# Row maxima of a 16-head attention: kept on chip and added by small matrix products, with shorter lags

## What was changed

The row maximum is written negated and in f16 straight into mcol, and the split into two parts is gone. One transpose a batch puts the 16 heads on 16 partitions, and ScalarE copies them to SBUF (mT). The second product no longer reads the maxima from q_st: for each head a product of a one-hot row (a column of the identity, broadcast) with mT adds them in PSUM. The four DMAs a batch are gone, and so the issue order on SP changes. A batch's second scores follow one round after its first, its product with V two and three rounds after, its normalisation three and its residual four; GpSimd does both halves of the subtraction for 14 batches in place of 12, and three of its four additions of the bias to x move into the loop. The projections of the last two chunks all stand in the first round. The expert weights are issued in a row, ahead of the batch loop's end.

```diff
-            def send_max(b):
-                sp.wait_ge(mT_ev, b + 1)
...
-                for i in range(4):
-                    sp.dma_start(q_st[SLOT * i + 3 * DH:SLOT * i + 3 * DH + 2, :, i, b * T:(b + 1) * T],
-                                 mT[2 * i:2 * i + 2, b % 2]).then_inc(m_ready[b % 4], 16)
-            for c in range(2):
+            for c in range(NC):
                 write_k(c)
                 write_q(c)
                 read_k(c)
...
-            for b in range(NB):
-                send_max(b)
...
+            for e in range(NE):
+                sp.dma_start(experts[:, e, 0:W_B2], wexp[e, :, 0:W_B2]).then_inc(ld_exp, 16)
+                sp.dma_start(experts[:, e, WCOPY:WCOL], wexp[e, :, W_B2:]).then_inc(ld_exp, 16)
...
-        DRAIN = NB - PV_LAG
+        DRAIN = NB - 2
...
 # GpSimd, in the loop over batches, after lo_part(b, 0) and lo_part(b, 1)
+                if b in (2, 4, 6):
+                    add_gbias(b // 2)
...
 # ScalarE
+            for c in range(2, NC):
+                k_hi_part(c)
+                v_hi_part(c)
+                ev_xnT(c)
+                q_hi_part(c)
+            for i in range(1, NB):
+                ev_mT(i - 1)
+                exps(i - 1, 0)
+                exps(i - 1, 1)
+                if i >= 3:
+                    ev_attnT(i - 3)
...
 # VectorE
             def rowmax(b, g):
...
-                dve.tensor_reduce(mx[:, b % 2, 4 * g:4 * g + 4], bankA[g % 2][:].rearrange("p (i s) -> p i s", i=4),
-                                  axis=AX.X, op=ALU.max).then_inc(max_done, 1)
-            def max_parts(b, n):
...
-                    dve.tensor_scalar(c[:, :, :, 0], m, -1.0, None, ALU.mult).then_inc(m_hi, 1)
...
-                    dve.scalar_tensor_tensor(c[:, :, :, 1], m, -1.0, c[:, :, :, 0], ALU.mult, ALU.subtract).then_inc(m_lo, 1)
+                dve.tensor_reduce(mcol[:, b % 2, 4 * g:4 * g + 4], bankA[g % 2][:].rearrange("p (i s) -> p i s", i=4),
+                                  axis=AX.X, op=ALU.max, negate=True).then_inc(max_done, 1)
...
             for i in range(NB):
...
                 rowmax(i, 0)
...
                 rowmax(i, 1)
...
+                if i >= 3:
+                    invert(i - 3)
+                if i >= 4:
+                    residual(i - 4)
+                if i >= 3:
+                    normalise(i - 3)
                 rowmax(i, 2)
...
 # TensorE
+            def scores_T(b, g):
...
                 pe.matmul(bankC_[g].rearrange("p (i t) -> p i t", i=4), k_st[:, g, b * T:(b + 1) * T],
-                          q_st[:, g, :, b * T:(b + 1) * T], start=True, stop=True).then_inc(s2_mm, 1)
+                          q_st[:, g, :, b * T:(b + 1) * T], start=True, stop=True)
+
+            def shift(b, g):
+                pe.wait_ge(mT_ev, b + 1)
+                for i in range(4):
+                    own_row = ident_h[0:NH, 4 * g + i:4 * g + i + 1].to_broadcast([NH, 128])
+                    ins = pe.matmul(bankC_[g][:, i * T:(i + 1) * T], own_row, mT[:, b % 2, :], start=False, stop=True,
+                                    skip_group_check=True)
+                ins.then_inc(s2_mm, 1)
...
+            for i in range(1, NB):
+                max_T(i - 1)
+                scores(i, 1)
+                scores_T(i - 1, 0)
+                scores_T(i - 1, 1)
+                if i >= 3:
+                    times_v(i - 3, 2)
+                    times_v(i - 3, 3)
+                shift(i - 1, 0)
+                shift(i - 1, 1)
+                scores(i, 2)
+                if i >= 4:
+                    times_wo(i - 4)
+                scores_T(i - 1, 2)
+                scores_T(i - 1, 3)
+                shift(i - 1, 2)
+                shift(i - 1, 3)
+                scores(i, 3)
                 if i >= 2:
+                    times_v(i - 2, 0)
+                if i >= 3:
+                    attn_T(i - 3)
+                if i >= 2:
+                    times_v(i - 2, 1)
                 if i + 1 < NB:
                     scores(i + 1, 0)
```

More of the change, by code:

```diff
@@ L121, in program @@
         gbias = sb("gbias", [128, D])
-        mx = sb("mx", [128, 2, NH])
-        mcol = sb("mcol", [128, 2, 32], F16)
-        mT = sb("mT", [8, 2, NG, T], F16)
+        mcol = sb("mcol", [128, 2, NH], F16)
+        mT = sb("mT", [NH, 2, T], F16)
         prob = sb("prob", [128, 2, NH * T])
@@ L209, in program @@
             sem(n) for n in ("tg_done", "b2g_done", "bias_mm", "gbias_done", "xb_done"))
-        s1_mm, max_done, m_hi, m_lo, mT_mm, mT_ev = (
-            sem(n) for n in ("s1_mm", "max_done", "m_hi", "m_lo", "mT_mm", "mT_ev"))
-        m_ready = [sem(f"m_ready{n}") for n in range(4)]
+        s1_mm, max_done, mT_mm, mT_ev = (sem(n) for n in ("s1_mm", "max_done", "mT_mm", "mT_ev"))
         s2_mm, exp_done, lo_pool, lo_dve, pv_mm = (
@@ L233, in program @@
         xbank, kbank, vbank, qbank = bankU, *bankC_[0:3]
-        S2_LAG = 3
-        PV_LAG = 4
-        OUT_LAG = 5
-        DRAIN = NB - PV_LAG
+        DRAIN = NB - 2
         NORM2_ROUND = 13
@@ L331, in read_q @@
                                  q_dram[:, i, :, :, TOKS[c]].rearrange("g d n t -> (d n) g t")).then_inc(q_ready[c], 16)
-            def send_max(b):
-                sp.wait_ge(mT_ev, b + 1)
-                if b >= 4:
-                    sp.wait_ge(m_ready[b % 4], 64 * (b // 4))
-                for i in range(4):
-                    sp.dma_start(q_st[SLOT * i + 3 * DH:SLOT * i + 3 * DH + 2, :, i, b * T:(b + 1) * T],
-                                 mT[2 * i:2 * i + 2, b % 2]).then_inc(m_ready[b % 4], 16)
-            for c in range(2):
+            for c in range(NC):
                 write_k(c)
@@ L446, in _, with add_gbias @@
             pool.wait_ge(xn_pool, NB - CB)
-            for c in range(NC):
+            def add_gbias(c):
                 pool.tensor_tensor(x_sb[:, c * CB:(c + 1) * CB, :], x_sb[:, c * CB:(c + 1) * CB, :],
                                    gbias[:].unsqueeze(1).to_broadcast([128, CB, D]), ALU.add).then_inc(xb_done, 1)
+            add_gbias(0)
             def lo_part(b, n):
@@ L581, in ev_mT @@
                 if b >= 2:
-                    act.wait_ge(m_ready[(b - 2) % 4], 64 * ((b - 2) // 4 + 1))
-                act.activation(mT[:, b % 2].rearrange("p g t -> p (g t)"), max_bank(b)[0:8, 0:256].bitcast(F16), ACT.Copy).then_inc(mT_ev, 1)
+                    act.wait_ge(s2_mm, 4 * (b - 1))
+                act.activation(mT[:, b % 2, :], max_bank(b)[0:NH, 0:T // 2].bitcast(F16), ACT.Copy).then_inc(mT_ev, 1)
             def ev_attnT(b):
@@ L633, in _ @@
             ev_mT(NB - 1)
[L634 to L648, removed]
+            exps(NB - 1, 0)
+            exps(NB - 1, 1)
+            norm2(0, range(6, 2 * CB))
+            ev_x2T(0)
+            ev_attnT(NB - 3)
+            std_x2(2, 3)
+            ev_x2T(1)
+            ev_attnT(NB - 2)
+            norm2(1, range(2 * CB, 3 * CB))
             ev_attnT(NB - 1)
@@ L745, in rowmax @@
                 if b >= 2 and g == 0:
-                    dve.wait_ge(m_lo, b - 1)
-                dve.tensor_reduce(mx[:, b % 2, 4 * g:4 * g + 4], bankA[g % 2][:].rearrange("p (i s) -> p i s", i=4),
-                                  axis=AX.X, op=ALU.max).then_inc(max_done, 1)
-            def max_parts(b, n):
[L752 to L757, removed]
-                    dve.tensor_scalar(c[:, :, :, 0], m, -1.0, None, ALU.mult).then_inc(m_hi, 1)
-                else:
-                    dve.wait_ge(m_hi, b + 1)
-                    dve.scalar_tensor_tensor(c[:, :, :, 1], m, -1.0, c[:, :, :, 0], ALU.mult, ALU.subtract).then_inc(m_lo, 1)
+                    dve.wait_ge(mT_mm, b - 1)
+                dve.tensor_reduce(mcol[:, b % 2, 4 * g:4 * g + 4], bankA[g % 2][:].rearrange("p (i s) -> p i s", i=4),
+                                  axis=AX.X, op=ALU.max, negate=True).then_inc(max_done, 1)
             def lo_part(b):
@@ L850, in _ @@
             for i in range(NB):
[L851 to L855, removed]
-                rowmax(i, 0)
[L857 to L862, removed]
-                rowmax(i, 1)
-                if out_b >= 1:
-                    residual(out_b - 1)
-                rowmax(i, 2)
[L867 to L870, removed]
+                rowmax(i, 0)
+                rowmax(i, 1)
+                if i == 0:
+                    k_lo_part(2)
+                if i >= 3:
[4 more added lines that the diff above has]
+                    normalise(i - 3)
+                rowmax(i, 2)
+                if i == 0:
+                    v_lo_part(2)
+                    q_lo_part(2)
+                if i >= 4:
+                    stats_x2(i - 4)
                 if i == NORM2_ROUND + 1:
@@ L873, in _ @@
                 rowmax(i, 3)
[L874 to L897, removed]
+                if i == 0:
+                    k_lo_part(3)
+                    v_lo_part(3)
+                    q_lo_part(3)
+                if i >= 4:
+                    aggr_x2(i - 4)
```

(153 more changed lines are left out.)

## What the kernel has to compute

```python
def attention(q, k, v):                       # (16, 128, 128) each, H = 16, DH = 8
    wq, wk, wv = ((t @ w.T + b).reshape(16, 128, H, DH) for ...)
    scores = einsum('bthd,bshd->bhts', wq, wk) / sqrt(8)
    probs = softmax(scores, axis=-1)
    return einsum('bhts,bshd->bthd', probs, wv).reshape(16, 128, 128) @ wo_w.T + wo_b

def ffn(x):
    top1 = argmax(x @ gate_w.T + gate_b, axis=-1)
    # each token: relu(x @ w1[e].T + b1[e]) @ w2[e].T + b2[e] for its own e = top1

x = x + tanh(g_xattn) * attention(layernorm(x), ctx, ctx)
x = x + tanh(g_ffn) * ffn(layernorm(x))
```

## Baseline

| | before |
|---|---|
| time, median of 3 runs (lowest to highest) | 202.26 us (201.1 to 202.49) |
| the profiled execution's own time | 201.88 us |
| its span in the profile | 200.0 us |
| PE busy | 155.9 us (78%) |
| DVE busy | 129.4 us (65%) |
| ACT busy | 87.8 us (44%) |
| POOL busy | 122.8 us (61%) |
| largest share of the chain that ended last | POOL prob_lo L457, 16% |

### Its profile

One profiled execution on the slowest core, in us unless ns is written; L12 is line 12 of the kernel. 1 busy time (PEld: TensorE's weight loads), 2 busy tenths in 40 slices (PEclk: granted clock), 3 DMA queues, 4 the chain that ended last, 5 costly groups with the idle time before them and its releaser, 6 DMA issues.

```text
span 200.0 us, 5366 instructions
## 1 busy us (share of the span) xinstructions
PE 155.9 (78%) x1812; PEld 118.7 (59%) x1812; DVE 129.4 (65%) x361; ACT 87.8 (44%) x173; POOL 122.8 (61%) x123
## 2 busy tenths in 40 slices
PE   7466298677888888888769989881968898989950
PEld 2145165335666666666538777650448898979940
DVE  7585259999799999999775795771011434444530
ACT  0445334357166666557987952300022433534410
POOL 7079994067477788888564628777010757667770
PEclk9997579999699999999988996999696999999995
DMA  5955972044332323333233702338485756759310
GB/s 177 263 197 183 234 236 60 8 124 132 87 85 86 107 84 110 110 111 114 103 107 111 228 15 83 110 110 304 142 284 169 250 183 205 262 164 297 133 41 13
DMA packets 22860, 29.09 MB, mean 145 GB/s; under 512 B 3086, under 2 KB 16784, under 8 KB 22816
## 3 DMA queue, kind: packets, MB, share of 16 engines
q1 hardware_dynamic: 20848, 24.97, 39.7%
q0 software_dynamic: 1408, 3.22, 4.6%
q10 hardware_dynamic: 576, 0.54, 0.8%
HBM read 14.42 MB, written 8.36 MB: 114 GB/s over the span
## 4 chain that ended last, share of the span: by engine, by line
PE 28%; POOL 22%; issue 20%; DVE 10%; DMA 9%; SPq 5%; ACT 3%; POOLq 1%; DVEq 0%
POOL prob_lo L457 16%; PE bankC L1247 6%; POOL out L492 4%; DMA x_sb<-in_x 3%; PE bankA L974 3%; PE bankX L1258 3%; PE bankU L1258 3%; DMA ctx_sb<-in_ctxT 3%; SPq L340 2%; DMA q_stack<-q_part 2%; PE bankC L1050 2%; POOL q_st L486 2%; PE bankX L1100 1%; PE bankC L1003 1%; PE bankC L974 1%
## 5 line engine op out<-in xcount | busy, mean ns | idle before, releaser
L457 POOL TENSOR_TENSOR prob_lo<-prob 128x1024 f16<-128x1024 f32 x28 | 52.6, 1893 | 29.9 <-ACT prob L577 29.9
L747 DVE TENSOR_REDUCE mx<-bankA 128x4 f32<-128x512 f32 x64 | 42.3, 672 | 7.4 <-PE bankA L1034 7.2
L1034 PE MATMUL bankA<-k_st,q_st 128*128 128x128 f16 x256 | 25.2, 227 | 10.4 <-DVE mx L747 6.9
L577 ACT ACTIVATE prob<-bankC 128x1024 f32<-128x1024 f32 x32 | 31.5, 1023 | 2.8 <-PE bankC L1050 2.7
L1034 PEld LDWEIGHTS bankA<-k_st,q_st 128*128 128x128 f16 x256 | 17.9, 101 | 22.7 <-DVE mx L747 15.1
L945 DVE TENSOR_SCALAR q_st<-bankC,q_st 128x128 f32<-128x128 f32 x40 | 12.2, 347 | 28.4 <-PE bankC L1247 28.4
L1066 PE MATMUL bankU<-v_sb,prob 128*128 128x9 f16 x256 | 23.4, 168 | 3.9 <-DVE attn L785 1.6
L1066 PEld LDWEIGHTS bankU<-v_sb,prob 128*128 128x128 bf16 x256 | 21.0, 98 | 6.2 <-issue 4.1
L492 POOL DMA_INDIRECT out<-q_st x20 | 19.8, 990 | 6.5 <-issue 6.5
L1068 PE MATMUL bankU<-v_sb,prob_lo 128*128 128x9 f16 x256 | 23.2, 167 | 0.0
L1067 PE MATMUL bankU<-v_sb,prob 128*128 128x8 f16 x256 | 23.2, 167 | 0.0
(11 more groups left out here) (121 smaller groups left out, 301.0 us busy)
## 6 DMA issues: line engine op xcount, KB each, us to landing
q_st<-experts SPq DMA_DIRECT2D x20, 322.0 KB, 3.1
q_st<-sorted_rows SPq DMA_DIRECT2D x20, 132.0 KB, 2.5
experts<-in_wexp SPq DMA_DIRECT2D x8, 258.0 KB, 2.7
k_st<-k_stack SPq DMA_DIRECT2D x4, 512.0 KB, 3.6
experts<-in_wexp SPq DMA_DIRECT2D x8, 256.0 KB, 3.0
k_stack<-k_part SPq DMA_DIRECT2D x12, 128.0 KB, 2.7
q_st<-q_stack SPq DMA_DIRECT2D x16, 96.0 KB
x_sb<-in_x SPq DMA_DIRECT2D x4, 256.0 KB, 6.9
```

Of the source, the lines that this page charges most:

```text
L457: pool.tensor_tensor(prob_lo[:, b % 2, h0 * T:h1 * T], prob[:, b % 2, h0 * T:h1 * T], hi_of(prob[:, b % 2, h0 * T:h1 * T]), ALU.subtract). ...
L577: act.activation(prob[:, b % 2, s], bankC[:, s], ACT.Exp, scale=SCALE).then_inc(exp_done, 1)
L747: dve.tensor_reduce(mx[:, b % 2, 4 * g:4 * g + 4], bankA[g % 2][:].rearrange("p (i s) -> p i s", i=4), axis=AX.X, op=ALU.max).then_inc(max ...
L1034: ins = pe.matmul(bankA[g % 2][:, i * T:(i + 1) * T], q_st[:, g, i, b * T:(b + 1) * T], k_st[:, g, b * T:(b + 1) * T], start=True, stop=True)
```

## Timing with the edit

Run time went up by 6.6%.

| | before | after |
|---|---|---|
| time, median (lowest to highest) | 202.37 us (201.1 to 202.49) | 229.01 us (214.74 to 246.64) |
| ratio to before, of the lower group | | 1.066, 95% interval 1.057 to 1.076 |
| the profiled execution's own time, and its span | 201.88 us, 200.0 us | 216.21 us, 214.4 us |
| PE busy | 155.9 us (78%) | 177.5 us (83%) |
| DVE busy | 129.4 us (65%) | 112.7 us (53%) |

The four executions after the change form two groups, 214.74 and 216.21 us against 241.82 and 246.64 us; the ratio and the profile are of the lower one, and the groups differ by how long TensorE ran at half its clock (mean granted clock 0.88 and 0.89 against 0.70 and 0.73).

The account below looks back on a forecast made before the run. It took a ring through GpSimd, VectorE and the exponentials to bound the batch loop, with little won per round; the last subtraction some 5.8 us earlier gave 202.3 - 5.8 = 196.5, predicted as 196 us, 188 to 202 us.

Parts of the forecast that it names:

- the price of these products: On TensorE in the batch loop: 16 small products cost 0.9 to 1.5 us a batch, less three transposes.
- the sum for the round: Batch loop: 2.6 us from last maximum to residual, then 2.2 us of VectorE work; round near 4.6 us, 4.2 to 5.0.
- The first subtraction on GpSimd: Start of the batch loop: it starts at about 38.5 us in place of 41.80, without the DMA round trip.
- the DMA round trip: Batch loop: four DMA issues a batch, 2.65 us of queue time, and the landing behind them go.
- the wait of the residual: VectorE: the residual of four batches ago stands before the third row maximum, its product issued behind the first eight shift products.
- The last subtraction on GpSimd: End of the batch loop: it starts at 38.5 + 64.4 + 4 = 106.9 us in place of 112.69, some 5.8 us earlier.
- The routing and the expert blocks behind it stay as they are: Behind the batch loop: no change in time, so the 5.8 us won carries to the end.
- The rival named: Batch loop: shift products and residual's wait stretch the round to 5.1 us; last subtraction 113.9, time 203.5 us; no separate chance.
- the scaling of the maxima: VectorE in the batch loop: 1.41 us, seemingly held by GpSimd; it and its remainder (0.16 us) go.

## Review

### Why the prediction was wrong

The main cause of the outcome is the 16 shift products a batch (the small products that add the row maxima), each over only 16 of TensorE's 128 rows. With them TensorE loses its clock: in the profiled execution after the change the granted clock fell from 1.00 to 0.50 at 111.2 us and was back at 141.9, with TensorE busy for 28.81 of 30.0 us in between. Besides, they lengthen TensorE's work in a round and make it the engine that a round waits for.

Three runs show it. With 12 of the 16 products left out the kernel took 200.8 us, the same as before (ratio 0.997, 0.987 to 1.007). With all 16 made 128 rows high, the rest unchanged, it took 206.2 us (ratio 1.020, 1.008 to 1.032), and the clock stayed at 1.00 through the loop. With the same 16 narrow products added to the kernel before, and nothing else changed, that kernel took 254.9 us.

The step of the prediction that failed is the price of these products. They were entered with 0.9 to 1.5 us of TensorE's time a batch and then left out of the sum for the round, and their effect on the clock stood at nothing. What came in its place: a round of 5.29 us in place of 4.6, and the stretch from the 14th batch to the count of tokens at a mean clock of 0.61 in place of 0.93: it took 39.11 us in place of 24.48, 14.6 us more, as much as the two spans differ.

Point by point:

- The first subtraction on GpSimd was put at about 38.5 us without the DMA round trip: it came at 39.97, in place of 41.80. The direction was right, and 1.8 of the 3.3 us came; no run puts the round trip back alone, so what share of it is the round trip's is not shown.
- The products were sized at 0.9 to 1.5 us a batch: 1.10 us by the chain of waits, two times 0.55. That was right. Not seen was that the four products behind each eight take 0.33 us, against 0.22 behind products of full height.
- The round was put at 4.6 us, 4.2 to 5.0, from VectorE's work and the wait of the residual. It became 5.29 us. What failed is that the sum for a round was made on VectorE and never on TensorE. The windows of before held the number: four rounds in 18.67 us with TensorE busy for 16.05, so 4.01 us a round. With 1.10 us more, and some of that back from three transposes, TensorE needs about 5 us (measured: busy for 20.02 us in four rounds), more than the 4.67 us of the round. VectorE, relieved, was busy for only 14.93 of 21.25 us. With 12 products fewer the round was 4.62 us.
- The last subtraction on GpSimd was put at 106.9 us, and came at 120.64. "The routing and the expert blocks behind it stay as they are" failed by nearly as much. From the last subtraction to the count of tokens it took 18.2 us before (112.69 to 130.86) and 25.8 us after (120.64 to 146.40), since TensorE went through it at half clock. From the count to the end little changed: 69.1 and 68.0 us. So the 14.4 us between the spans are 8.0 us up to the last subtraction, 7.6 us behind it, less 1.1 us. The 14th batch was still only 0.9 us late; the drain behind it, mostly at half clock, lost the rest.
- The rival named, a round of 5.1 us with 203.5 us in all, named the right products. With the products at full height, where the clock holds in the loop, the round was 5.00 us and the last subtraction came at 113.58 us (113.9 by the rival); the time was 206.2 us. That the clock could go was not considered, though every sum took its durations from rows at 1.00.
- That GpSimd held up the scaling of the maxima (1.41 us) is a reading that no run tests. The new trace has a case like it: an operation on 128x8 elements, which took 0.17 us before, took 1.72 us and ended at 109.21 us, and the half of GpSimd's work that began at 107.29 us ended at 109.18. The Trainium skill speaks of such pairs (SBUF — State Buffer, "SBUF: two separate sides"): a VectorE operation with two SBUF inputs and a GpSimd operation that reads SBUF exclude each other for a whole instruction. The trace agrees for this operation, which reads two (mv and rstd). The scaling read only mx, so it is another case, and what held it stays open.

What stays open: what starts a fall in a given execution. An idle stretch of 1.61 us stood ahead of one, but filling it, and moving the operation that made it, left the time between 209 and 251 us, and one fall came in the steady loop with TensorE busy for 18.47 of 19.60 us before it. Open too is the drain. With products of full height it still ran at half clock for 19.7 us, so the height of the products explains the loss in the loop and only a part of that in the drain. Up to the count of tokens the profiled execution after the change was 15.5 us behind before (146.40 against 130.86), the one with full height 6.9 us (137.71). The change also takes 8 of 36 filler products (128 rows, 384 columns, their result unused) out of the drain. That is not needed for the loss: the kernel of 254.9 us had all 36, and the one of 200.8 us had 28. But with ten fillers ahead of the drain and 16 more in it the clock of one trace was 0.89 from 146 us to the count, against 0.65 with the ten alone. Whether more fillers would help the kernel with full height, no run shows.

### What to carry to other kernels

Before work moves to an engine, add it to that engine's own busy time in a round, not only to that of the engine that sets the round now: 4.01 us plus 1.10 us did not fit into 4.67 us. A product over few rows saved TensorE no time here (eight took 0.55 us, and 0.46 at full height) and can lose it the clock, so make it full height with zeros where the operand allows. When executions of one kernel spread by 15%, read the granted clock by stage before anything else.

### What the runs showed of the hardware

- TensorE's clock stayed at half for 103.5 us while the engine was busy for 103.1 of them, in the loop of the changed kernel with its idle stretch filled, which has 16 narrow products a batch. In the changed kernel itself it came back at 141.9 us, when thirteen filler products of 128 rows and 384 columns in a row had been running since 139.1 us. The Trainium skill (TensorE: Matmul & The Clock Gate, "What's actually happening") says that the clock is set by how busy the engine has recently been. By the busy time in these traces that does not hold; the measurement decides. In the loop, at equal count, order and columns, the height of the products made the difference. In the drain height is not the whole of it: there the clock was at 0.51 for 16.7 us with products of full height, and TensorE was busy for 15.9 of them.
- At full clock and in the same order, eight products of 16 rows and 128 columns took 0.55 us by the chain of waits, and the four products of 128 rows behind them 0.33 us. With all of them 128 rows high it was 0.46 and 0.22 us.
- At half clock a round of the changed kernel (the run with the idle stretch filled) took 7.97 us against 5.29, so the loss of the clock costs 2.68 us a round, four times what the round itself had lost (0.62 us).
